# A four-layer recurrent kernel: its loading phase in a new order on all five engines, weight chunks in halves, maxima from sums of squares

### What does this kernel compute?

```python
ys = cond * 512 ** -0.5
x = x + einsum('bsi,io->bso', x * ys[:, None], W0) * rsqrt(einsum('bi,io->bo', ys*ys, W0*W0) + 1e-8)[:, None]
h = scan(lambda h, xw: tanh(h @ Wh1 + xw), cond, x @ Wx1 + b1)            # 128 steps
x = x + h
hyper = gelu((layernorm(cond) * ln_g + ln_b) @ w1 + b1_) @ w2 + b2         # 512 -> 2*512*8, per sequence
layer = base + A @ B.T                                                    # rank 8, of hyper, per sequence
x = x + (x + x @ layer)
# LSTM, 128 steps, from h = cond, c = 0
a = x @ Wx3 + b3 + h @ Wh3;  i, f, o, g = sigmoid, sigmoid, sigmoid, tanh of the quarters of a
c = f * c + i * g;  h = o * tanh(c)
x = x + h
```

### What was edited?

Loading phase: ACT issues the small inputs, and SP begins with w0 and then x, Wx1, Wh1, w1. POOL makes only the identity; DVE derives the other constants from it. The scales of W0, Wx1, Wh1 and base come from row sums of squares (ACT) and no longer from maxima (DVE, W0 excepted, which had squares before). W0, Wx1 and base are kept in the order in which they were loaded, and the dense products read every fourth column of them as their weights; Wh1 is still reordered. The chunks of Wx3 and Wh3 are converted in halves, and the lo of one half may run beside the hi of the next. Two copies and the copy of aeT move from DVE to ACT. The order of the work is new on ACT, DVE, POOL and PE. Main loop: the hidden state of layer 1 is written straight to x2, and x1 is added once per tile (the tile's four steps in one instruction) in place of once per step.

```diff
@@ SP: order of the loads, small inputs moved to ACT @@
-            for j in range(KC):
-                sp.dma_start(condT_sb[FB * j:FB * j + FB], by_block(condT, j)).then_inc(ld_cond, 16)
-            sp.dma_start(ln_rows[:, 0], cond).then_inc(ld_cond, 16)
-            sp.dma_start(ln_rows[:, 1], ln_g.partition_broadcast(B)).then_inc(ld_cond, 16)
-            sp.dma_start(ln_rows[:, 2], ln_b.partition_broadcast(B)).then_inc(ld_cond, 16)
-            sp.dma_start(hb1T_sb[:], hb1T).then_inc(ld_cond, 16)
...
-            load_weight(hw1, W1_SLOT, ld_w1)
             load_weight(wx1, WX1_SLOT, ld_wx1)
             load_weight(wh1, WH1_SLOT, ld_wh1)
+            load_weight(hw1, W1_SLOT, ld_w1)
...
@@ POOL: fewer constants, new order of the spreads @@
-            for k in range(KC):
-                nc.gpsimd.affine_select(out=fold[:], in_=fold[:], compare_op=ALU.not_equal, fill=1.0,
-                                        base=-B * k, pattern=[[-1, B]], channel_multiplier=1).then_inc(consts_ready, 1)
-                pool.wait_ge(consts_ready, 3 + k)
-            for g in range(RANK):
-                nc.gpsimd.affine_select(out=same_b[:], in_=same_b[:], compare_op=ALU.not_equal, fill=1.0,
-                                        base=-BH * g, pattern=[[-1, BH]], channel_multiplier=1)\
-                  .then_inc(consts_ready, 1)
-                pool.wait_ge(consts_ready, 3 + g + KC)
...
@@ ACT: conversions and squares @@
-            def weight_high(w_hi, slot, s_w):
-                for oc in range(KC):
-                    high(turned_chunk(w_hi, oc), loaded_chunk(big[:, slot], oc), s_w).then_inc(w_hi_ready, 1)
+
+            def unused_squares(in_, column, count):
+                act.wait_ge(sq_ready, count)
+                squares(unused16, in_, column)
+
+            def w0_high(half):
+                act.wait_ge(w0_scale_ready, 1)
+                high(w0_hi[:, chunks_of(half)], loaded(big[:, W0_SLOT])[:, chunks_of(half)], s_w0).then_inc(w0_hi_ready, 1)
...
+            def base_squares():
+                act.wait_ge(base_ready, KC)
+                unused_squares(late[:], 4, 3 + 2 * KC)
...
-                wait(act, wx3_lo_ready, k)
-                high(wx3_part(0, k), wx3_staged(k), s_wx3).then_inc(wx3_hi_ready, 1)
-
-            def wh3_high(k):
-                if k == 0:
+                wait(act, wx3_lo_ready, 2 * k - 1)
+                high(wx3_part(0, k)[:, columns_of(half)], wx3_staged(k)[:, columns_of(half)], s_wx3).then_inc(wx3_hi_ready, 1)
...
             def rnn(r):
+                i, s = r // STEPS, r % STEPS
+                h = x2T[i % X2_RING][:, :, s]
                 act.wait_ge(rnn_pre_ready, r + 1)
-                wait(act, x2_ready, r)
-                nc.scalar.activation(rnn_h[:], rnn_pre[:], ACT.Tanh).then_inc(rnn_h_ready, 1)
+                if s == 0:
+                    wait(act, x2_lo_ready, i - X2_RING + 1)
+                nc.scalar.activation(h, rnn_pre[:], ACT.Tanh).then_inc(rnn_h_ready, 1)
                 act.wait_ge(rnn_h_ready, r + 1)
-                high(rnn_h16[:, :, 0], rnn_h[:], s_h).then_inc(rnn_hi_ready, 1)
+                high(rnn_h16[:, :, 0], h, s_h).then_inc(rnn_hi_ready, 1)
...
@@ ACT: order of the loading phase @@
+            for j in range(KC):
+                act.dma_start(condT_sb[FB * j:FB * j + FB], by_block(condT, j)).then_inc(ld_cond, 16)
+            act.dma_start(ln_rows[:, 0], cond).then_inc(ld_rows, 16)
+            act.dma_start(ln_rows[:, 1], ln_g.partition_broadcast(B)).then_inc(ld_rows, 16)
+            act.dma_start(ln_rows[:, 2], ln_b.partition_broadcast(B)).then_inc(ld_rows, 16)
+            act.dma_start(hb1T_sb[:], hb1T).then_inc(ld_rows, 16)
+
             act.wait_ge(ln_var_ready, 1)
             nc.scalar.activation(ln_s[:, 1:2], ln_s[:, 0:1], ACT.Sqrt).then_inc(ln_root_ready, 1)
             act.wait_ge(ld_w0, 16)
             squares(big[:, SQ_SLOT], big[:, W0_SLOT], 1)
-            act.wait_ge(w_scale_ready, 1)
-            weight_high(w0_hi, W0_SLOT, s_w0)
+            act.wait_ge(ld_wx1, 16)
+            unused_squares(big[:, WX1_SLOT], 2, 1)
+            act.wait_ge(aeT_ps, 1)
+            nc.scalar.activation(aeT, ps_z[:, 0:P].rearrange("p (k b) -> p k b", b=B), ACT.Copy).then_inc(aeT_ready, 1)
+            act.wait_ge(dsum_parts, 1)
+            nc.scalar.activation(folded, ps_x3[:], ACT.Copy).then_inc(dsum_moved, 1)
+            act.wait_ge(ld_wh1, 16)
+            unused_squares(big[:, WH1_SLOT], 3, 2)
+            w0_high(0)
+            xs_high(0)
+            w0_high(1)
+            act.wait_ge(u_parts, 1)
+            act.wait_ge(dsum_ready, 1)
+            nc.scalar.activation(folded, ps_z[:], ACT.Copy).then_inc(u_moved, 1)
             act.wait_ge(d_var_ready, 1)
             nc.scalar.activation(root_d, var_d, ACT.Sqrt).then_inc(d_root_ready, 1)
-            xs_high(0)
+            wx1_high(0)
+            wx1_high(1)
+            for oc in range(KC):
+                wh1_high(oc)
+            act.wait_ge(h_scale_ready, 1)
+            high(rnn_h16[:, :, 0], condT_sb[:], s_h).then_inc(h0_hi, 1)
             act.wait_ge(u_ready, 1)
             nc.scalar.activation(hyperT, hyperT, ACT.Gelu).then_inc(hyper_ready, 1)
-            act.wait_ge(w_scale_ready, 2)
-            weight_high(wx1_hi, WX1_SLOT, s_wx1)
             x1_high(0)
-            act.wait_ge(w_scale_ready, 3)
-            weight_high(wh1_hi, WH1_SLOT, s_wh1)
-            act.wait_ge(h_scale_ready, 1)
-            high(rnn_h16[:, :, 0], condT_sb[:], s_h).then_inc(h0_hi, 1)
+            wx3_squares(0)
+            wx3_squares(1)
+            xs_high(1)
+            wx3_squares(2)
             rnn(0)
-            xs_high(1)
-            wx3_squares(0)
+            copy_rows(0)
+            wx3_squares(3)
+            xs_high(2)
             rnn(1)
-            copy_rows(0)
-            wx3_squares(1)
             x1_high(1)
+            wx3_high(0, 0)
+            wx3_high(0, 1)
             rnn(2)
-            wx3_squares(2)
-            wx3_squares(3)
+            wx3_high(1, 0)
+            wx3_high(1, 1)
+            wh3_squares(0)
             rnn(3)
-            xs_high(2)
-            wx3_high(0)
-            wx3_high(1)
+            copy_rows(1)
+            wx3_high(2, 0)
+            wh3_squares(1)
+            wh3_squares(2)
             rnn(4)
-            wx3_high(2)
             x1_high(2)
+            wh3_squares(3)
+            wx3_high(2, 1)
+            base_squares()
+            a_high()
+            x2_high(0)
+            base_high(0)
+            base_high(1)
             rnn(5)
-            wx3_high(3)
-            copy_rows(1)
-            x2_high(0)
-            wh3_squares(0)
+            wx3_high(3, 0)
+            wx3_high(3, 1)
+            copy_rows(2)
+            wh3_high(0, 0)
             rnn(6)
-            wh3_squares(1)
-            a_high()
-            rnn(7)
-            wh3_squares(2)
-            wh3_squares(3)
+            wh3_high(0, 1)
             zm_high(0)
-            base_high()
-            for k in range(KC):
-                wh3_high(k)
-            copy_rows(2)
-            x2_high(1)
+            wh3_high(1, 0)
+            wh3_high(1, 1)
+            wh3_high(2, 0)
             copy_rows(3)
+            wh3_high(2, 1)
+            wh3_high(3, 0)
+
+            nc.scalar.activation(unused[:], s_h, ACT.Sigmoid)
             b_high()
             act.wait_ge(tile_g_ready, 2)
             high(lstm_h16[:, 0], condT_sb[:], tile_g[:, 0, 1:2]).then_inc(lstm_hi_ready, 1)
+            wh3_high(3, 1)
             low_rank_share(0)
             x3_high(0)
+            rnn(7)
+            x2_high(1)
...
@@ DVE @@
+            def wx1_low(half):
+                dve.wait_ge(wx1_hi_ready, half + 1)
+                low(flat(wx1_lo[:, chunks_of(half)]), flat(loaded(big[:, WX1_SLOT])[:, chunks_of(half)]), s_wx1,
+                    flat(wx1_hi[:, chunks_of(half)])).then_inc(wx1_lo_ready, 1)
...
-                nc.vector.scalar_tensor_tensor(rnn_h16[:, :, 1], rnn_h[:], s_h, rnn_h16[:, :, 0],
+                nc.vector.scalar_tensor_tensor(rnn_h16[:, :, 1], x2T[i % X2_RING][:, :, s], s_h, rnn_h16[:, :, 0],
                                                ALU.mult, ALU.subtract).then_inc(rnn_lo_ready, 1)
-                wait(dve, x2_lo_ready, i - X2_RING + 1)
-                nc.vector.tensor_tensor(x2T[i % X2_RING][:, :, s], x1T[i % 2][:, :, s], rnn_h[:], ALU.add)\
-                  .then_inc(x2_ready, 1)
+
+            def x2(i):
+                dve.wait_ge(rnn_lo_ready, STEPS * (i + 1))
+                nc.vector.tensor_tensor(x2T[i % X2_RING], x2T[i % X2_RING], x1T[i % 2][:], ALU.add).then_inc(x2_ready, 1)
...
+            def wx3_low(k, half):
+                dve.wait_ge(wx3_hi_ready, 2 * k + half + 1)
+
+                if half == 0:
+                    wait(dve, wx3_lo_ready, 2 * k)
+                low(wx3_part(1, k)[:, columns_of(half)], wx3_staged(k)[:, columns_of(half)], s_wx3,
```

(213 more changed lines are left out.)

158 lines of the change are left out of this document (73 added, 85 removed).

### Where does the old version spend its time?

The page is one execution under the profiler, slowest core; times in us unless marked ns, Lnnn a source line. Parts: engine busy times, 40 slices in busy tenths (PEclk is TensorE's granted clock), DMA queues, the critical chain, the costliest instruction groups (busy, mean ns, idle before and its releaser), DMA issues.

```text
span 1247.2 us, 50735 instructions
## 1 busy us (share of the span) xinstructions
PE 1155.6 (93%) x22740; PEld 755.4 (61%) x22740; DVE 877.9 (70%) x2483; ACT 478.1 (38%) x1148; POOL 55.4 (4%) x89
## 2 busy tenths in 40 slices
PE   4565699999999999999999999999999999999985
PEld 2452366666666666666666666666666666666642
DVE  6667577777777777777777777777777777776653
ACT  4366333334333333333433333333433333334332
POOL 1000000000000000000000000000000000000000
PEclk9787699999999999999999999999999999999999
DMA  8955000000000000000000000000000000000000
GB/s 301 369 217 161 1 16 9 17 19 20 20 19 20 19 20 9 13 20 20 20 20 19 20 20 12 12 18 20 20 19 20 19 20 19 10 4 11 11 11 18
DMA packets 49065, 51.00 MB, mean 41 GB/s; under 512 B 5984, under 2 KB 38752, under 8 KB 47184
## 3 DMA queue, kind: packets, MB, share of 16 engines
q1 hardware_dynamic: 48848, 47.77, 12.2%
HBM read 39.36 MB, written 8.39 MB: 38 GB/s over the span
## 4 chain that ended last, share of the span: by engine, by line
PE 46%; DVE 29%; ACT 14%; issue 9%; SPq 0%; DVEq 0%; ACTq 0%; DMA 0%; POOL 0%; POOLq 0%
PE ps_gates L1254 15%; PE ps_gates L1246 14%; PE ps_x L1186 7%; ACT rows L479 4%; PE ps_rnn L1270 3%; DVE gates_ring L935 3%; ACT gates_ring L581 2%; DVE lstm_hT L946 2%; PE ps_lr L1186 2%; DVE late L924 2%; PE ps_rnn L1273 2%; ACT x L479 2%; DVE x_ring L787 2%; PE ps_z L1186 2%; DVE x1T L751 2%
## 5 line engine op out<-in xcount | busy, mean ns | idle before, releaser
L1254 PE MATMUL ps_gates<-big,lstm_h 128*32 128x512 f16 x6144 | 355.0, 380 | 15.8 <-ACT lstm_h L479 15.6
L1246 PE MATMUL ps_gates<-big,rows 128*32 128x512 f16 x6144 | 355.8, 381 | 4.1 <-DVE rows L693 4.1
L1246 PEld LDWEIGHTS ps_gates<-big,rows 128*32 128x32 f16 x6144 | 165.1, 97 | 172.5 <-issue 6.7
L1254 PEld LDWEIGHTS ps_gates<-big,lstm_h 128*32 128x32 f16 x6144 | 152.5, 96 | 170.7 <-ACT lstm_h L479 23.3
L935 DVE SCALAR_TENSOR_TENSOR gates_ring<-ps_gates,tile_un,rows 128x256 f32<-128x256 f32 x256 | 111.5, 477 | 45.4 <-PE ps_gates L1254 45.4
L581 ACT ACTIVATE gates_ring<-gates_ring 128x256 f32<-128x256 f32 x128 | 53.4, 417 | 203.1 <-DVE gates_ring L935 203.1
L1270 PEld LDWEIGHTS ps_rnn<-rnn_h,wh_hi 128*128 128x128 f16 x2048 | 90.5, 96 | 59.3 <-issue 51.8
L1270 PE MATMUL ps_rnn<-rnn_h,wh_hi 128*128 128x64 f16 x2048 | 120.6, 192 | 4.6 <-DVE rnn_h L784 4.4
L1273 PE MATMUL ps_rnn<-rnn_h,wh_lo 128*128 128x32 f16 x2048 | 115.9, 177 | 0.0
L479 ACT ACTIVATE lstm_h<-lstm_hT,tile_g 128x128 f16<-128x128 f32 x128 | 51.4, 402 | 121.0 <-DVE lstm_hT L946 121.0
L1186 PE MATMUL ps_l<-xs,w_hi 128*128 128x128 f16 x1024 | 81.8, 225 | 14.2 <-DVE xs L693 14.2
(11 more groups left out here) (183 smaller groups left out, 1583.7 us busy)
## 6 DMA issues: line engine op xcount, KB each, us to landing
ring<-in_hw SPq DMA_DIRECT2D x16, 1024.0 KB, 8.5
xT_sb<-in_xT SPq DMA_DIRECT2D x128, 64.0 KB, 2.3
outT<-late SPq DMA_DIRECT2D x128, 64.0 KB, 2.1
big<-in_wx SPq DMA_DIRECT2D x5, 1024.0 KB, 7.8
big<-in_wh SPq DMA_DIRECT2D x5, 1024.0 KB, 13.7
big<-in_w SPq DMA_DIRECT2D x1, 1024.0 KB, 5.5
big<-in_hw SPq DMA_DIRECT2D x1, 1024.0 KB, 5.9
late<-in_base SPq DMA_DIRECT2D x1, 1024.0 KB, 19.1
```

The source lines that it names most:

```text
L1246: nc.tensor.matmul(ps_gates[t % 2][B * j:B * j + B, :], x16[:, part, k, at:at + B], wx3_part(w_part, k)[:, GW * j:GW * j + GW], start=(n = ...
L1254: last = nc.tensor.matmul(ps_gates[t % 2][B * j:B * j + B, :], lstm_h16[:, part, k], wh3_part(w_part, k)[:, GW * j:GW * j + GW], start=Fal ...
```

### How long did it take before?

| what | value |
|---|---|
| median of 3 runs | 1248.8 us (1247.47 to 1250.23) |
| profiled execution, its own time | 1248.96 us |
| span in the trace | 1247.2 us |
| busy, whole span | PE 1155.6 us (93%), DVE 877.9 (70%), ACT 478.1 (38%), POOL 55.4 (4%) |

### Did it help?

New time over old: 0.9708, so faster.

The changed kernel takes 1212.4 us (median of 4 runs, 1211.63 to 1212.77) against 1248.55 us: a ratio of 0.9708 with a 95% interval of 0.9692 to 0.9725, 36 us less. The span in the trace went from 1247.2 to 1211.0 us.

A forecast was written before the change was run, and what follows sets the result against it. The loop was taken as bound by PE, the loading phase by how the engines' orders interlock. 7 us before the first recurrent step and 21 us from there to the loop made 28 us, so 1221 us, range 1208 to 1233.

The forecast's parts named there:

- 28 us: Loading phase: 7 us up to the first recurrent step plus 21 us from there to the loop, which starts near 113 us.
- Wh3's serial conversion holds the loop back, and halves relieve it: End of loading phase: everything waits for Wh3's conversion; overlapping halves take up to 2 us from each of eight chunks.
- the last w2 loads then set the end: End of loading phase: with waits filled by conversions, the last products of w2 (16 MB), not Wh3, set the end.
- the first recurrent step comes 7 us earlier: Loading phase: its sum, at 45.8 us, comes about 7 us earlier; W0 issued 4 to 5 us sooner, two maxima leave DVE.
- 95 us from that step to the loop become 74: Loading phase, first recurrent step to loop: halves, base's maximum and strided conversion, and filled waits save 21 us.
- the loop keeps its length: Main loop: PE is busy 218 of 220 us, so merging x1's adds only frees DVE, a quarter idle; no gain.
- strided weights could cost 157 us: Dense products, every fourth column as weights: if loads are unhidden, 34 ns on each of 4,608, about 1378 us; slower 0.06.

### Why was the prediction right, and which of its steps were wrong?

The prediction said 1221 us, within 1208 to 1233, and faster; 1212.4 us was measured, against 1248.55 us before. The direction, the place of the gain (the start of the main loop) and the bound (the last loads of w2) came out. Three steps missed. That the total was close is in part luck, since the terms made up for each other: 28 us were added up mostly from the cheaper pieces, and much of the 30.6 us measured there came from the order, which had no term of its own.

**The main cause.** The loading phase before the loop is 30.6 us shorter: the first gate product of the loop begins at 110.8 us and began at 141.4. Two things make it up. The last product of w2 ends at 98.4 us in place of 121.5, 23.1 us earlier. And from there to the loop it is 12.4 us in place of 19.9: the maximum that DVE takes of that product for the scale of B begins at 99.1 us, 0.7 us after it, where before the last two such maxima stood behind the serial conversion of Wh3, which ran from 112.5 to 130.1 us, and the first of them began at 130.0, 8.5 us after the last product. The new order alone (whole chunks, maxima and strided conversions kept, x1 added per step; the small inputs, some copies and the constants on other engines, as changed) starts the loop 22.0 us earlier; the cheaper pieces alone in the old order (halves, weights split in place, sums of squares, x1 added per tile) start it 18.7 us earlier; both give 30.6, less than the sum of 40.7. By the ratios the two kernels gain 21 and 22 us of the 36. So the order and the pieces carry like shares of the loading phase, and they overlap: the order alone ends the last product of w2 16.9 us earlier and the pieces alone 11.5, both together 23.1. How much single steps of the new order are worth, or single pieces other than the halves, no run shows.

**That Wh3's serial conversion holds the loop back, and halves relieve it: right, sized too large.** Up to 2 us for each of eight chunks, some 16 us, were counted. Halves alone in the old order gave 9 us (1239.8 us, ratio 0.9924), with Wh3 in 11.6 us in place of 17.6; with Wx3 in halves too, Wh3 began only 0.5 us earlier. Going back to whole chunks in the new order took 1215.6 us, 3 us more, which the intervals do not tell from nothing: there B's maximum no longer stands behind the last of Wh3.

**That the last w2 loads then set the end: right.** The chain of the changed kernel goes through the last 1 MB buffer of w2, issued at 84.4 us when a buffer came free and landed at 97.3, then the last product of w2 and 12.4 us of mostly dependent small work: copy, maximum, scale, split of B, low-rank product, x3, its split. The kernel with whole chunks in the new order has the same chain. Neither the order nor the cheaper pieces bring that about alone: with the order alone the copy of that product waited 0.8 us for ACT's part of a whole chunk of Wh3, and in the old order, with all the cheaper pieces, B's maximum still began at Wh3's end (112.6 us), 2.6 us after the last product.

**That the first recurrent step comes 7 us earlier: wrong.** It came 1.7 us later, at 47.5 us against 45.8. The cheaper pieces alone, in the old order, bring it to 39.9 us, 5.9 us earlier; the new order takes that back (with the order alone it came at 50.4). W0 was issued 4.7 us sooner, as counted, but the inputs that moved to ACT's queue were left out of the account. Their transfers share the engines with megabyte loads: a 2 KB input landed 9.0 us after its issue in place of 1.7, and ACT, whose first instruction waits for what DVE makes of them, began its squares at 15.3 us and not at 11.0, with W0 there since 6.5 us. Besides, four w2 products now stand ahead of that step on PE in place of two, and they need the Gelu, which ACT makes after the splits of Wx1 and Wh1: it began at 35.3 us in place of 25.4, and PE stood idle for 2.3 us until it was there. Behind that the granted clock was 0.56 (38 to 43 us), and three w2 products took 5.2 us in place of 2.8. With the small inputs issued first by SP, and all else as changed, the 2 KB input took 1.7 us again and the step came at 42.3 us, 5.3 us earlier; 2.3 of these are the earlier Gelu, and the rest goes with the clock, which was 1.00 there. It was worth less than 1 us at the end (1211.6 us, not to be told apart): the head of a phase that is bound at its tail gives little. The Trainium skill's page "DMA: Bandwidth & Descriptors", section "Queues, rings and completion order", says that each DMA engine takes turns between the queues packet by packet; by that rule small inputs on a second queue would not wait for all of the big loads, and the trace agrees, since the last of them landed at 14.1 us, before w1 (issued at 5.0, 11.8 us to landing). Even so the 16 KB inputs took 5.6 us in place of 2.2, and the 2 KB one 9.0 in place of 1.7.

**That 95 us from that step to the loop become 74: too little.** They became 63.3 us. The estimate was 16 us for the halves, 2.3 for base's maximum and 2 for its strided conversion, and nothing for the order. The cheaper pieces alone took 12.8 us out of this stretch (82.8 us), the new order alone 26.6 (69.0 us), both 32.3. Part of the order's share is work that moved ahead of the step, two w2 products among it, so the start of the loop is the fairer measure: 18.7, 22.0 and 30.6 us earlier. The early step that wasn't and the larger gain behind it left the start of the loop at 110.8 us, with 113 foretold.

**That the loop keeps its length: wrong, by 5.6 us.** It was argued that PE is busy for 218 of 220 us and DVE for three quarters, so that a shorter add on DVE is free. The mean hid one step in four. In the step in which DVE also makes the scales of a tile and x1, DVE is late for the gates, and PE waits 0.3 to 0.5 us for the hidden state of the LSTM, once per tile (3.5 to 5.4 us in eleven waits between 400 and 800 us; 2.0 us in eight are left with the change). The merged add takes 0.2 us out of the chain of that step (the add is recorded with 0.28, and part of it overlaps the next instruction); 5.6 us over 32 tiles are 0.18 us each. Adding x1 once per step again in the changed kernel took 1217.2 us, and all four kernels with the add per step spend 1104.9 to 1108.0 us from the first gate product to the end, all four with the add per tile 1100.0 to 1100.8.

**That strided weights could cost 157 us: they cost nothing.** The price, 34 ns for each load, came from no row. The weight load of 128 fp16 columns, four columns apart, is recorded with 113 ns in place of 98, and 24 dense matmuls of 128 columns take 1.34 us as before. The Trainium skill's page "SBUF — State Buffer", section "Door 1: The DMA port swizzle", says that reads run at full rate as long as at least two of them fall in one 16-byte line; a step of 8 bytes has exactly two. The trace agrees nearly: the load is 15 ns longer all the same, and the matmuls over it keep their pace. No run here has a wider step, nor a strided load under fewer than 128 moving columns.

### What carries over to other kernels?

Where a phase is full of short waits on every engine, order and cheaper pieces are two ways to the same slack: measure each alone before adding their gains. Look for the chain that ends last at the tail of the phase, here a ring buffer whose load is issued only when PE has used the one before; work moved ahead of that helps, an earlier head of the phase hardly does. And look at what stands in front of it in each engine's order: before, a maximum of 0.7 us waited 8.5 us behind a conversion that it does not need. In a loop that one engine fills to 99%, take the busy share step by step: the missing per cent can be one step in which another engine sets the pace, and an instruction moved out of that step pays in full.

### What did the runs show of the hardware?

In these traces one DVE operation per tile stretches by about 1 us beside a POOL operation that reads and writes SBUF. The timeline of DVE and POOL, before and then changed:

```profile
519.68 1.43 DVE L787 TENSOR_TENSOR x_ring<-x1T,rnn_h 128x128 f32<-128x128 f32 x1
519.69 1.26 POOL L442 TENSOR_TENSOR xsT<-xT_sb,ysT 128x512 f32<-128x512 f32 x1 [6.93 <-issue]
```

```profile
520.77 1.27 POOL L439 TENSOR_TENSOR xsT<-xT_sb,ysT 128x512 f32<-128x512 f32 x1 [6.74 <-issue]
520.90 1.30 DVE L841 SCALAR_TENSOR_TENSOR rnn_h<-x_ring,scales,rnn_h 128x128 f16<-128x128 f32 x1 [0.35 <-ACT rnn_h L476]
```

The add takes 0.28 us elsewhere and 1.43 here; in the changed kernel that add is gone from this step and the split of the hidden state, 0.35 us elsewhere, takes 1.30. Which operation it is varies with what DVE has under way when POOL starts. Of 18 such places between 200 and 800 us it was the add in 10, the split in 2 and a small operation of the scales in 6 before, and the split in 9 and a small one in 9 with the change. So the hold of about 1 us was not removed, it fell on a neighbour, and only the add's own share was gained. The Trainium skill's page "SBUF — State Buffer", section "Who interferes with whom", says that a DVE instruction with two SBUF inputs contends with a GpSimd instruction that reads SBUF; the trace agrees for the add and the split. Operations with one tensor input are held as well, such as this one of the changed kernel, 0.17 us elsewhere, beside a POOL operation at 486.61:

```profile
486.77 1.14 DVE L730 TENSOR_SCALAR m_exp<-m_exp 128x3 int32<-128x3 int32 x1
```

No run here moved the POOL instruction.
